# Graph GRU layers in one pass: the first three later groups normalised on ScalarE, and a reordered start

### Which function is being tuned?

```python
h = jnp.maximum(_layernorm(x, axis=-1), 0.0)
A = (adj != 0).astype(x.dtype)
for l in range(5):
    m = jnp.einsum('bnd,de->bne', h, weight[l])
    agg = jnp.einsum('bij,bid->bjd', A, m)
    gi = agg @ w_ih.T + b_ih
    gh = h @ w_hh.T + b_hh
    i_r, i_z, i_n = jnp.split(gi, 3, axis=-1)
    h_r, h_z, h_n = jnp.split(gh, 3, axis=-1)
    r, z = sigmoid(i_r + h_r), sigmoid(i_z + h_z)
    n = tanh(i_n + r * h_n)
    h = (1.0 - z) * n + z * h
out = x + h * mask[..., None]
```

### Which lines change?

ScalarE normalises groups 1 to 3, as x * rstd + shift, with the shift made on POOL. All five V products are made before the first aggregation, those of layers 2 to 4 copied by ScalarE to SBUF (`v_raw`) and split at items 7 to 8, 12 to 13 and 17 to 18. The SP queue loads in a new order, with `w_hh` moved to it. VectorE's entry work stands in a new order. h0 of groups 1 to 5 is summed an item earlier. TensorE runs 6 transposes of the identity ahead of the first aggregation and 10 behind it. The ring of the statistics grows from 3 to 8 buffers.

```diff
+        ACT_NORMS = (1, 2, 3)
+        DVE_NORMS = [g for g in range(G) if g not in ACT_NORMS]
+        ADJ_RING, NAT0_RING, NAT_RING, STAT_RING, Z_RING = 6, 3, 4, 8, 3
...
-        LATE_V = {3: 3, 4: 4}
+        stat_step = [-1, -1, -1, -1, -1, 1] + [stat_of[g] for g in range(FIRST_GROUPS, G)]
+        norm_step = [-1, -1, -1, 0, 0, 2] + [norm_of[g] for g in range(FIRST_GROUPS, G)]
+        nat_hi_step = [-1, -1, -1, 0, 1, 3] + [norm_of[g] + 1 for g in range(FIRST_GROUPS, G)]
+        nat_lo_step = [-1, -1, -1, 0, 1, 3] + [norm_of[g] + 1 for g in range(FIRST_GROUPS, G)]
+        edge_step = [-1, -1, -1, -1, -1, 3] + [norm_of[g] + 1 for g in range(FIRST_GROUPS, G)]
+        LATE_V = {2: 8, 3: 13, 4: 18}
+        V_BANKS = [ps_in, ps_z[1], ps_z[2], ps_r, ps_z[0]]
...
-            for g in range(4):
-                load(g)
+            load_x(0)
+            load_x(1)
+            sp.dma_start(whh[:, :], w_hh_t).then_inc(whh_loaded, DMA)
+            load_adj(0)
+            load_x(2)
+            load_x(3)
+            turn_h0(0)
+            load_adj(1)
+            load_x(4)
+            load_adj(2)
+            load_adj(3)
+            turn_h0(1)
+            load_adj(4)
+            load(5)
...
                     if k == 0:
                         pe.wait_ge(whh_lo_ready, 1)
-                        pe.wait_ge(v_lo_ready, 1)
+                        pe.wait_ge(v_raw_ready, len(LATE_V))
...
+            def keep_clock(n):
+                pe.wait_ge(bound_ready, 1)
+                for i in range(n):
+                    nc.tensor.transpose(graph(ps_hn, i % GRAPHS), ident[:, :], ident[:, :])
...
             nc.tensor.matmul(ps_hn[:, 0:GATES], ones[:, :], squares[:, :], start=True, stop=True).then_inc(squares_done, 1)
+            for layer in range(2, L):
+                v_product(layer)
+            keep_clock(6)
             aggregate(0)
+            keep_clock(10)
...
+            def act_normalise(g):
+                i = ACT_NORMS.index(g)
+                act.wait_ge(shift_ready, i + 1)
+                take_x_bank(act, "norm", g)
+                for b in range(GRAPHS):
+                    last = nc.scalar.activation(graph(ps_x, b), x_in[g][:, b, :], ACT.Identity, bias=shift[i][:, b:b + 1],
+                                                scale=rstd[g % STAT_RING][:, b:b + 1])
+                last.then_inc(act_normed, 1)
...
+            def v_copy(layer):
+                act.wait_ge(v_done, layer + 1)
+                nc.scalar.copy(v_raw[layer][:, :], V_BANKS[layer][:, 0:W3]).then_inc(v_raw_ready, 1)
...
             nat_high(0)
+            v_copy(2)
+            v_copy(3)
+            v_copy(4)
             act.wait_ge(scale_ready, 1)
             nc.scalar.activation(whh_hl[:, HI, :], whh[:, :], ACT.Copy, scale=scale[:, 0:1]).then_inc(whh_hi_ready, 1)
             v_high(0)
+            act_normalise(1)
             nat_high(1)
             agg_high(0)
             v_high(1)
-            v_high(2)
+            act_normalise(2)
             nat_high(2)
...
             weight_bound()
+            nat_low(0)
             edge_matrix(0)
-            nat_low(0)
             weight_scale()
-            normalise(1)
+            statistics(2)
...
             v_low(0)
+            weight_unscale()
+            statistics(3)
+            nat_low(1)
             edge_matrix(1)
-            nat_low(1)
             agg_low(0)
-            statistics(2)
             v_low(1)
-            v_low(2)
-            normalise(2)
+            statistics(4)
+            nat_low(2)
             edge_matrix(2)
-            nat_low(2)
...
+                if g in ACT_NORMS:
+                    j = ACT_NORMS.index(g)
+                    nc.gpsimd.tensor_scalar(minus_mean[j][:, :], moment[i][:, :, 0], -1.0, 0.0, ALU.mult,
+                                            ALU.add).then_inc(minus_mean_ready, 1)
+                    nc.gpsimd.tensor_tensor(shift[j][:, :], minus_mean[j][:, :], rstd[i][:, :],
+                                            ALU.mult).then_inc(shift_ready, 1)
...
             root_of_variance(2)
+            root_of_variance(3)
             h0(0)
+            root_of_variance(4)
+            h0(1)
...
-                    if FIRST_AT[g] == step + 1:
+                    if g >= 2 and FIRST_AT[g] == step + (2 if g <= 5 else 1):
                         h0(g)
```

More of the change, by code:

```diff
@@ L119, in gnn_kernel @@
         x_block = ring("x_block", X_RING, [P, GRAPHS, P // BLOCK, BLOCK])
-        ADJ_RING, NAT0_RING, NAT_RING, STAT_RING, Z_RING = 6, 3, 4, 3, 3
+        ACT_NORMS = (1, 2, 3)
+        DVE_NORMS = [g for g in range(G) if g not in ACT_NORMS]
+        ADJ_RING, NAT0_RING, NAT_RING, STAT_RING, Z_RING = 6, 3, 4, 8, 3
         x_in = ring("x_in", G, [P, GRAPHS, P])
@@ L134, in gnn_kernel @@
         rstd = ring("rstd", STAT_RING, [P, GRAPHS])
+        minus_mean, shift = (ring(name, len(ACT_NORMS), [P, GRAPHS]) for name in ("minus_mean", "shift"))
+        v_raw = ring("v_raw", L, [P, W3])
         ps_r, ps_hn, ps_in, ps_agg, ps_x = bank("ps_r"), bank("ps_hn"), bank("ps_in"), bank("ps_agg"), bank("ps_x")
@@ L157, in gnn_kernel @@
         var_ready, rstd_ready, normed_ready = sem("var_ready"), sem("rstd_ready"), sem("normed_ready")
+        act_normed = sem("act_normed")
+        minus_mean_ready, shift_ready = sem("minus_mean_ready"), sem("shift_ready")
+        v_raw_ready = sem("v_raw_ready")
         edges_ready, nat0_hi_ready, nat0_lo_ready = sem("edges_ready"), sem("nat0_hi_ready"), sem("nat0_lo_ready")
@@ L190, in part, with v_source, wait_normed @@
             return t[:, i * GRAPHS:(i + 1) * GRAPHS, :].rearrange("p g c -> p (g c)")
-        EARLY, FIRST_GROUPS = 3, 6
+        FIRST_GROUPS = 6
         stat_of, norm_of = entry_steps(FIRST_AT, [k + 2 for k in LEAVING], FIRST_GROUPS)
[L195 to L199, removed]
-        LATE_V = {3: 3, 4: 4}
-        def v_bank(layer):
-            return {0: ps_in, 1: ps_z[1], 2: ps_z[2]}.get(layer, ps_x)
+        stat_step = [-1, -1, -1, -1, -1, 1] + [stat_of[g] for g in range(FIRST_GROUPS, G)]
[5 more added lines that the diff above has]
+        V_BANKS = [ps_in, ps_z[1], ps_z[2], ps_r, ps_z[0]]
+        def v_source(layer):
+            return v_raw[layer][:, :] if layer in LATE_V else V_BANKS[layer][:, 0:W3]
+        def wait_normed(eng, g):
+            if g in ACT_NORMS:
+                eng.wait_ge(act_normed, ACT_NORMS.index(g) + 1)
+            else:
+                eng.wait_ge(normed_ready, DVE_NORMS.index(g) + 1)
         holders = [("norm", g) for g in range(G) if norm_step[g] < 0]
         for step in range(ITEMS + 3):
-            holders += [("v", v) for v, at in LATE_V.items() if at == step]
             holders += [("out", k) for k in LEAVING if k + 2 == step and k not in (LAST, LAST - 2)]
@@ L229, in take_x_bank @@
                 eng.wait_ge(nat0_lo_ready, which + 1)
-            elif kind == "v":
-                eng.wait_ge(v_lo_ready, which + 1)
             else:
@@ L288, in store, with load_block_masks @@
                 sp.dma_start(out_g[g], x_in[g][:, :, :]).then_inc(stored, DMA)
-            for g in range(4):
-                load(g)
+            def load_block_masks(i):
+                sp.dma_start(block_masks[i * BLOCK:(i + 1) * BLOCK, :, :, :], mask_blocks).then_inc(block_mask_loaded, DMA)
             def store_last(k):
@@ L303, in _ @@
             plan += [(max(k + 2.4, nxt - 2.5), 1, turn_h, k) for nxt, k in comes_back]
-            plan += [(nat_lo_step[g] + (1.7 if g >= EARLY else g * 0.1), 0, turn_h0, g) for g in range(G)]
-            plan += [(max(-0.9, FIRST_AT[g] - 14) + g * 0.01, 2, load, g) for g in range(4, G)]
+            plan += [(max(nat_lo_step[g], -0.5) + (0.7 if g < FIRST_GROUPS else 1.7), 0, turn_h0, g) for g in range(2, G)]
+            plan += [(max(FIRST_AT[g] - 14, 2.0 if g < 7 else 2.6), 2, load, g) for g in range(FIRST_GROUPS, G)]
+            load_x(0)
[12 more added lines that the diff above has]
+            load(5)
             for _, _, do, which in sorted(plan, key=lambda p: p[:2]):
                 do(which)
-                if do is load and which == 5:
+                if do is load and which == 7:
                     for i, k in enumerate(PE_EXITS):
                         sp.dma_start(masks[:, i, :], mask[ORDER[k][0]]).then_inc(mask_loaded, DMA)
-                if do is load and which == 8:
-                    for i in range(P // BLOCK):
-                        sp.dma_start(block_masks[i * BLOCK:(i + 1) * BLOCK, :, :, :], mask_blocks).then_inc(block_mask_loaded, DMA)
+                if do is load and which in range(8, 8 + P // BLOCK):
+                    load_block_masks(which - 8)
             sp.wait_ge(stored, (len(PE_EXITS) + 1) * DMA)
@@ L349, in from_h @@
                         pe.wait_ge(whh_lo_ready, 1)
-                        pe.wait_ge(v_lo_ready, 1)
+                        pe.wait_ge(v_raw_ready, len(LATE_V))
+                    if k == 1:
```

(98 more changed lines are left out.)

### What did one profiled run look like?

One profiled execution on the slowest core, in us unless ns is written; L12 is line 12 of the kernel. 1 busy time (PEld: TensorE's weight loads), 2 busy tenths in 40 slices (PEclk: granted clock), 3 DMA queues, 4 the chain that ended last, 5 costly groups with the idle time before them and its releaser, 6 DMA issues.

```text
span 384.1 us, 6468 instructions
## 1 busy us (share of the span) xinstructions
PE 361.1 (94%) x2128; PEld 183.8 (48%) x2128; DVE 309.7 (81%) x615; ACT 280.2 (73%) x421; POOL 311.9 (81%) x281
## 2 busy tenths in 40 slices
PE   6587799999999999999999999999999999999992
PEld 5233344555555554555555555555555555555550
DVE  3999887787877898998878888698776857767896
ACT  3355587788877877778787787868787787877763
POOL 2347989999989999989899898898798687878663
PEclk9699999999999999999999999999999999999997
DMA  8592385429443529275692565817283247734243
GB/s 235 130 232 39 75 99 105 97 44 189 84 109 57 110 35 210 32 140 81 104 170 49 108 94 100 120 18 120 55 122 73 51 87 98 123 70 69 49 69 102
DMA packets 163776, 37.98 MB, mean 99 GB/s; under 512 B 144928, under 2 KB 163616, under 8 KB 163744
## 3 DMA queue, kind: packets, MB, share of 16 engines
q1 hardware_dynamic: 162496, 36.60, 52.3%
q10 hardware_dynamic: 1248, 0.99, 0.9%
HBM read 12.40 MB, written 4.19 MB: 43 GB/s over the span
## 4 chain that ended last, share of the span: by engine, by line
PE 75%; DVE 12%; DMA 3%; issue 3%; POOL 2%; SPq 2%; ACT 2%; DVEq 0%; POOLq 0%
PE ps_r L341 8%; PE ps_r L340 8%; PE ps_r L339 8%; PE ps_z L341 7%; PE ps_z L340 7%; PE ps_z L339 7%; PE ps_agg L333 4%; PE ps_agg L334 4%; PE ps_hn L339 4%; PE ps_hn L341 4%; PE ps_hn L340 4%; PE ps_in L341 4%; PE ps_in L340 4%; PE ps_in L339 4%; DVE ps_x L573 2%
## 5 line engine op out<-in xcount | busy, mean ns | idle before, releaser
L800 POOL TENSOR_TENSOR hT<-n,d 128x512 f32<-128x512 f32 x79 | 100.5, 1272 | 39.0 <-DVE d L605 39.0
L794 POOL TENSOR_TENSOR d<-hT,n 128x512 f32<-128x512 f32 x79 | 102.3, 1295 | 2.6 <-ACT n L457 2.6
L457 ACT ACTIVATE n<-t,bih,unscale 128x512 f32<-128x512 f32 x79 | 64.2, 813 | 38.6 <-DVE t L599 38.6
L585 DVE TENSOR_TENSOR agg_hl<-ps_agg,agg_hl 128x512 f16<-128x512 f32 x80 | 54.8, 686 | 42.6 <-ACT agg_hl L440 42.1
L807 POOL TENSOR_TENSOR hT_hl<-hT,hT_hl 128x512 f16<-128x512 f32 x64 | 74.0, 1157 | 5.1 <-ACT hT_hl L489 4.8
L440 ACT CAST agg_hl<-ps_agg 128x512 f16<-128x512 f32 x80 | 46.7, 584 | 25.6 <-PE ps_agg L334 25.2
L444 ACT ACTIVATE r<-ps_r,bsum,unscale 128x512 f32<-128x512 f32 x79 | 61.5, 779 | 4.6
L593 DVE SCALAR_TENSOR_TENSOR t<-ps_hn,bhn,r 128x512 f32<-128x512 f32 x79 | 59.1, 748 | 7.0 <-ACT r L444 5.8
L450 ACT ACTIVATE ps_z<-ps_z,bsum,unscale 128x512 f32<-128x512 f32 x79 | 59.3, 751 | 7.3 <-PE ps_z L341 6.7
L599 DVE TENSOR_TENSOR t<-ps_in,t 128x512 f32<-128x512 f32 x79 | 54.7, 692 | 8.2
L605 DVE TENSOR_TENSOR d<-ps_z,d 128x512 f32<-128x512 f32 x79 | 53.9, 682 | 1.1 <-POOL d L794 1.0
(11 more groups left out here) (109 smaller groups left out, 692.3 us busy)
## 6 DMA issues: line engine op xcount, KB each, us to landing
x_in<-in_x SPq DMA_DIRECT2D x16, 256.0 KB, 3.4
adj_in<-in_adj SPq DMA_DIRECT2D x16, 256.0 KB, 4.2
x_block<-in_x SPq DMA_DIRECT2D x48, 64.0 KB, 2.5
out<-x_block SPq DMA_DIRECT2D x48, 64.0 KB, 2.0
nat<-hT_hl SPq DMA_TRANSPOSE x64, 3.3
out<-x_in SPq DMA_DIRECT2D x2, 256.0 KB, 2.4
wt<-in_weight_t ACTq DMA_DIRECT2D x1, 320.0 KB, 4.9
hT_hl<-nat SPq DMA_TRANSPOSE x16, 3.2
```

Source lines behind the costliest of these rows:

```text
L457: nc.scalar.activation(n_sb[k % 2][:, :], t_sb[k % 2][:, :], ACT.Tanh, bias=bih[:, 2:3], scale=unscale[:, 0:1]).then_inc(n_ready, 1)
L794: nc.gpsimd.tensor_tensor(d_sb[k % 2][:, :], hT[g][:, :], n_sb[k % 2][:, :], ALU.subtract).then_inc(diff_ready, 1)
L800: nc.gpsimd.tensor_tensor(hT[g][:, :], n_sb[k % 2][:, :], d_sb[k % 2][:, :], ALU.add).then_inc(h_ready, 1)
```

### How fast was the old version?

| | |
|---|---|
| median time | 386.06 us |
| profiled execution, its own time | 386.05 us |
| its span in the trace | 384.1 us |
| TensorE matmul busy (PE) | 361.1 us, 94% |
| VectorE busy (DVE) | 309.7 us, 81% |
| ScalarE busy (ACT) | 280.2 us, 73% |
| GpSimd busy (POOL) | 311.9 us, 81% |

### What happened to the run time?

New time over old: 0.9752, so faster.

The changed kernel takes 376.25 us (4 runs, 376.01 to 376.39) against 386.21 us before: a ratio of 0.9752, with a 95% interval of 0.9735 to 0.9768. The quotient of the two medians is 0.9742, inside that interval; by the medians it is faster by 9.96 us. The profiled execution took 376.26 us, with a span of 374.4 us.

What follows compares the result with a forecast made beforehand. TensorE was taken as the limit from 60 to 370 us, so only the start could gain. Gains of 1.5, 1.0, 1.7 and 2.5 us sum to 6.7 us, taking 386.1 to 379.4 us, range 376.3 to 384.0.

Steps and rivals of the forecast that it cites:

- The start: Ahead of the first product: with x of group 1 loaded second, its statistics and so that product come about 1.5 us earlier.
- The clock: From 15 to 19 us the granted clock of 0.59 costs about 1.6 us; the dummies should win back 1.0 us.
- The V products: Those of layers 3 and 4 leave the items, which takes 1.7 us of work off TensorE there.
- The three copies of V: At least 0.5 us each ahead of ScalarE's splits; part of the slower case, first items 2 to 3 us later, 388.5 us, slower 0.10.
- The waits: From 19 to 60 us TensorE loses 7.5 us; about 2.5 us gained, with three normalisations moved from VectorE to ScalarE.
- soon becomes the next limit: From 19 to 60 us POOL, busy 31.84 of 41 us, keeps nearly all its sums, holding the gain in waits to about 2.5 us.

### Why the prediction had the right direction and too small a size

It said 379.4 us by four terms: 1.5 for an earlier first product, 1.0 for the clock, 1.7 for V products out of the items, 2.5 of the 7.5 us that TensorE idled from 19 to 60 us. Measured were 376.25 us, at the lower edge of its range of 376.3 to 384.0. Two terms came out about right, one was worth nothing, and one was less than half of what was gained.

**The main cause.** The change is faster because TensorE's idle time between 15 and 60 us falls from 7.5 to 2.3 us and the V products (1.7 us) leave the items, behind a start that is 1.3 us earlier. (The remaining 1.6 us between the spans are quicker first products; without the dummy transposes that keep the clock up they are not quicker, the idle time is 1.3 us, and the kernel takes the same time.) The idle time falls because the entry of a group, from the load of x over statistics, normalisation, split and transpose to its first product, runs ahead of TensorE at every link at once. Undone singly in the changed kernel, the links cost 6.5 us (place of the transposes of h0 of groups 4 and 5 in SP's queue, which the change puts ahead of those of h of items 0 and 1), 4.8 us (order of the loads, with VectorE's new order left standing), 4.0 us (normalisation back on VectorE), 1.4 us (h0 summed ahead on POOL) and 1.4 us (V split late). They add up to 18.1 us where the whole change is worth 10.0, so they are no separate gains. In the two largest a part is clock: TensorE idled for 5.72 us with the transposes put back and for 3.05 us with the old loads, and behind these waits the granted clock was 0.50 from 36 to 40 us and 0.66 from 24 to 28 us.

Normalisation on ScalarE put alone into the kernel before gave nothing (ratio 1.001, 0.9992 to 1.0027). It did take away TensorE's waits for VectorE and ScalarE in item 1, 1.65 us, and TensorE was ready for item 2 by 26.0 us in place of 27.30. But the transpose of h0 of group 2, which was split by 19.47 us, left SP's queue only at 23.08, behind loads and masks, and landed 6.1 us later; TensorE waited 3.20 us for it and then ran at a granted clock of 0.64 from 28 to 32 us. In the changed kernel this transpose leaves at 18.76 us. What it would give to move it alone is open.

**The start, 1.5 us: right.** x of group 1 lands earlier, statistics begin at 6.58 in place of 7.81 us, and the first product at 13.74 in place of 15.06, 1.3 us earlier. With the loads back in the old order it stood at 15.27.

**The clock, 1.0 us: wrong.** The dummy transposes do hold the clock at full speed (before, it was 0.59 from 15 to 19 us). Without them it was 0.74 there, after 2.18 us of idling, and the kernel still took 376.33 us. The slow products used up what are waits with the dummies, 0.72 us for VectorE and 0.24 us for a transposed h0, and a first product that was 0.30 us earlier in that run; by 34.4 us both kernels stood at the same place. The prediction priced the clock from the rows without asking what TensorE would wait for next.

**The V products, 1.7 us: right in mechanism.** They run in TensorE's idle time ahead of the first item, and the wait of 1.05 us in front of one is gone with them; no run put them alone back into the items. The three copies of V, feared as the way to a slower kernel, cost nothing: ScalarE had finished them at 10.87 us and then still waited for the scale, until 11.28 us.

**The waits, 2.5 us: the term that failed.** It was 5.2 us from 15 to 60 us. The prediction took relief of VectorE as the gain and POOL as the brake that "soon becomes the next limit". VectorE was indeed what held TensorE: with the normalisations put back there, the aggregation of item 1 waits 1.98 us in place of 0.72 and the time is 380.27 us. But POOL took 37.16 us of work from 19 to 60 us in place of 31.84 in the same stretch; it was short of input before, not of time. And the prediction left out SP's queue, the link that costs most when undone: with the transpose of group 4's h0 behind that of h of item 0, loads and masks, TensorE waited 5.72 us at one place and the kernel took 382.74 us.

The queue is strict both ways. In the kernel before, the same places for the transposes made it slower, 388.19 us (ratio 1.0068, 1.0039 to 1.0097): group 5 was split only at 46.82 us there, all that stood behind its transpose moved back, and for the transposed h of item 2 TensorE waited 2.71 us in place of 0.94. In the changed kernel group 5 goes out at 36.41 us. What group 4's place would give by itself in the kernel before is open.

The Trainium skill, Perfetto Trace Analysis, section "Tensor Engine Instruction (MATMUL, LD_WEIGHTS)", notes that the queues of ACT and DVE are strict FIFO. The traces agree: with the old load order VectorE stood for 3.00 us at the statistics of a group whose x had not landed, and TensorE for 3.05 us for a gate whose instruction came later on VectorE.

### What carries over to other kernels?

In a pipelined start, follow one unit's entry through every in-order queue, the DMA queue included, and ask at each place whether what stands ahead is ready sooner; relief of the busiest engine pays only when the links before and after it are early too (4.0 us within the change, none alone). Price a slow stretch by what waits at its end: a lower clock whose slow work ends inside other waits costs nothing (376.33 against 376.25 us), one behind a long wait comes on top of it (nine products in 3.39 in place of 1.73 us). Effects found by undoing single parts of a chain may add up to far more than the whole.

### What did the runs show of the hardware?

One issue of a transposing DMA holds SP for 1.23 to 1.34 us in most cases where a plain load mostly holds it for 0.43 to 0.58, so each transpose in front costs the next one more than a microsecond. A transposed h0 lands 3.2 us after its issue (median of both kernels); it took 4.3 us for group 2 in the kernel before, and 6.1 us with the normalisation alone on ScalarE. A normalisation of 128x512 takes 1.60 us in four instructions on ScalarE and 1.32 to 1.35 us on VectorE.
